# A four-layer graph network: exponentials of the attention scores written in place into PSUM

**Profiler page.** One profiled execution on the slowest core, in us unless ns is written; L12 is line 12 of the kernel. 1 busy time (PEld: TensorE's weight loads), 2 busy tenths in 40 slices (PEclk: granted clock), 3 DMA queues, 4 the chain that ended last, 5 costly groups with the idle time before them and its releaser, 6 DMA issues.

```text
span 310.3 us, 6452 instructions; the slowest of 8 cores (306.1 to 310.3 us)
## 1 busy us (share of the span) xinstructions
PE 267.5 (86%) x1876; PEld 188.2 (61%) x1876; DVE 250.6 (81%) x821; ACT 220.0 (71%) x645; POOL 147.8 (48%) x309
## 2 busy tenths in 40 slices
PE   7575999999999899999967999987999995586750
PEld 7354777777877677877745654444666664354420
DVE  2678878989898998889888699985898979968772
ACT  2156886778768586765876447788899894779883
POOL 1006050320505214050354757778688875577775
PEclk9779999999999999999999999999999999959795
DMA  7999973000000000000001323342111311125411
GB/s 176 186 329 251 290 157 124 0 2 2 2 0 3 0 3 3 0 2 0 3 0 35 70 48 70 73 69 50 36 34 35 70 36 34 35 39 100 136 69 69
DMA packets 31171, 20.47 MB, mean 66 GB/s; under 512 B 26144, under 2 KB 27296, under 8 KB 30752
## 3 DMA queue, kind: packets, MB, share of 16 engines
q1 hardware_dynamic: 31136, 20.06, 27.7%
HBM read 11.67 MB, written 2.10 MB: 44 GB/s over the span
## 4 chain that ended last, share of the span: by engine, by line
PE 33%; DVE 30%; POOLq 15%; issue 9%; ACT 6%; POOL 4%; DMA 2%; SPq 0%; DVEq 0%
PE bank L86 18%; DVE a_prob L521 8%; POOLq L821 6%; POOLq L816 6%; ACT a_prob L392 6%; PE bank L723 3%; POOLq L823 3%; POOL n_shift L824 3%; DVE a_negmax L509 3%; PE bank L1253 2%; PE bank L696 2%; DVE a_weight L517 2%; PE bank L1259 2%; DMA a_w_raw<-in_w_qkv 2%; PE bank L685 2%
## 5 line engine op out<-in xcount | busy, mean ns | idle before, releaser
L392 ACT ACTIVATE a_prob<-bank,a_negmax 128x128 f32<-128x128 f32 x128 | 45.1, 377 | 22.5 <-DVE a_negmax L509 22.5
L326 POOL TENSOR_TENSOR a_gate<-a_exp_adj,s_adj 128x256 f32<-128x256 f32 x8 | 6.3, 790 | 83.9 <-ACT a_exp_adj L386 61.2
L86 PE MATMUL bank<-a_xt_hi,a_w_hi 128*128 128x256 f16 x128 | 36.3, 283 | 3.9 <-DVE a_w_lo L566 3.9
L521 DVE SCALAR_TENSOR_TENSOR a_prob<-a_prob,a_weight,a_gate 128x128 f32<-128x128 f32 x128 | 37.9, 358 | 1.1
L86 PE MATMUL bank<-a_xt_hi,a_w_lo 128*128 128x256 f16 x128 | 36.2, 283 | 0.0
L86 PE MATMUL bank<-a_xt_lo,a_w_hi 128*128 128x256 f16 x128 | 36.1, 282 | 0.0
L817 POOL TENSOR_TENSOR n_rstd<-n_veps,s_minus_half 128x1 f32<-128x1 f32 x48 | 29.5, 615 | 7.1 <-issue 0.4
L723 PE MATMUL bank<-a_w_out,a_ctx_t 128*128 128x256 f32 x128 | 30.8, 383 | 0.0
L829 ACT ACTIVATE s_x<-n_y,n_shift,n_rstd 128x256 f32<-128x256 f32 x47 | 27.9, 596 | 3.7 <-POOL n_shift L824 3.6
L338 POOL TENSOR_TENSOR a_rstd<-a_veps,s_minus_half 128x1 f32<-128x1 f32 x16 | 10.0, 627 | 37.5 <-DVE a_veps L536 37.3
L392 ACT ACTIVATION_READ_ACCUMULATOR a_prob<-bank,a_negmax 128x1 f32 x128 | 27.7, 216 | 0.0
(11 more groups left out here) (198 smaller groups left out, 819.1 us busy)
## 6 DMA issues: line engine op xcount, KB each, us to landing
a_xt<-in_xt SPq DMA_DIRECT2D x8, 256.0 KB, 15.2
s_x<-in_x SPq DMA_DIRECT2D x2, 1024.0 KB, 16.6
result<-s_x SPq DMA_DIRECT2D x7, 256.0 KB, 2.3
a_w_raw<-in_w_qkv SPq DMA_DIRECT2D x3, 512.0 KB, 6.2
s_adj_t<-in_adj_t SPq DMA_DIRECT2D x1, 1024.0 KB, 22.1
s_adj<-in_adj SPq DMA_DIRECT2D x1, 896.0 KB, 16.7
a_w_out<-in_w_out SPq DMA_DIRECT2D x1, 512.0 KB, 14.5
b_w_in<-in_w SPq DMA_DIRECT2D x1, 512.0 KB, 20.9
```

The source lines that it names most:

```text
L86: last = nc.tensor.matmul(dst, left[a][kt], right[b][kt], start=i == 0, stop=i == len(passes) - 1)
L392: last = nc.scalar.activation(self.prob[s][:, c, :], self.ps_score[s][:, c * N:(c + 1) * N], ACT.Exp, bias=self.negmax[s][:, c:c + 1], acc ...
L521: last = nc.vector.scalar_tensor_tensor(out=self.prob[s][:, c, :], in0=self.prob[s][:, c, :], scalar=self.weight[s][:, c:c + 1], in1=self. ...
```

**Old kernel.**

- time, median of 3 runs (lowest to highest): 313.63 us (312.3 to 313.98)
- the profiled execution: its time, span of its slowest core: 312.06 us, 310.3 us
- busy on the slowest core: TensorE, VectorE, ScalarE, GpSimd: 86%, 81%, 71%, 48% of the span
- chain that ended last: TensorE, VectorE, ScalarE: 33%, 30%, 6% of the span
- exponentials, L392: 128 activations; 128 reads of the accumulator: 45.1 us busy; 27.7 us busy
- weighing, L521: 128 operations: 37.9 us busy
- VectorE idle ahead of the weights (L516), ended by the exponentials: 12.7 us

**Computes.**

```python
qkv = (x @ W_qkv).reshape(B, N, HEADS, 3, DIM_HEAD)           # B=128, N=128, 8 heads of 64
dots = jnp.einsum('bhid,bhjd->bhij', q, k) * scale
dots = jnp.where(m2, dots, -big)
attn = jax.nn.softmax(dots, axis=-1) * LA
attn = attn + LG * adj + LD * jnp.exp(-dist)
out = jnp.einsum('bhij,bhjd->bhid', attn, v)
...
return out @ W_out + b_out
...
x = _layernorm(x + _L0_gnn_ref(x, nodemask, adj, adj, L0_gnn_W_qkv, L0_gnn_W_out, L0_gnn_b_out), axis=-1)
```

**Change tried.** The exponentials go back to the place their scores came from, in the PSUM bank, and the weighing reads them there and writes its result to `prob[s]` in SBUF as before. Three waits of TensorE, ahead of its next writes to the two banks, are on the semaphore of the weighing (`attn`) in place of that of the exponentials (`exp_done`).

```diff
@@ exp_scores
         for c in range(HEAD_PAIRS):
-            last = nc.scalar.activation(self.prob[s][:, c, :], self.ps_score[s][:, c * N:(c + 1) * N], ACT.Exp,
+            block = self.ps_score[s][:, c * N:(c + 1) * N]
+            last = nc.scalar.activation(block, block, ACT.Exp,
                                         bias=self.negmax[s][:, c:c + 1], accum_out=self.rowsum[s][:, c:c + 1])
@@ weigh
-            last = nc.vector.scalar_tensor_tensor(out=self.prob[s][:, c, :], in0=self.prob[s][:, c, :], scalar=self.weight[s][:, c:c + 1],
+            last = nc.vector.scalar_tensor_tensor(out=self.prob[s][:, c, :], in0=self.ps_score[s][:, c * N:(c + 1) * N], scalar=self.weight[s][:, c:c + 1],
                                                   in1=self.gate[m % 2][:, gg, :], op0=ALU.mult, op1=ALU.add)
@@ score
-        wait(pe, self.exp_done, 2 * g)
+        wait(pe, self.attn, 2 * g)
@@ Layer1.tensor
             if g == 1:
-                pe.wait_ge(self.layer0.exp_done, 2 * G)
+                pe.wait_ge(self.layer0.attn, 2 * G)
...
             if old == 0:
                 pe.wait_ge(self.sh.adj_t_loaded, 16)
-                pe.wait_ge(self.layer0.exp_done, 2 * G)
+                pe.wait_ge(self.layer0.attn, 2 * G)
```

**Forecast.** For some ten first-layer graphs the chain runs through VectorE nearly without a break, and once per graph through ScalarE; TensorE paces before. VectorE loss 0.5 - collision 0.7 - ScalarE 0.8 = -1.0 us, about 312.6 us, range 309.5 to 315.5.

**After the run.** New time over old: 0.9951, so close to no change.

The median of 21 runs each is 311.49 us for the kernel after and 313.64 us for the kernel before; the ratio is 0.9951, with a 95% interval of 0.9929 to 0.9973, so the kernel is about half a per cent (1.5 us) faster. The ratio leaves out the executions in a slower state, such as all those of 317 us and more, which the medians contain, so it is not the quotient of the medians. The profiled execution after took 312.56 us, with a span of 310.8 us on its slowest core. That span is no shorter than the 310.3 us of before: one execution's slowest core varies by more than the effect, so the effect has to be read from the stretch in which the change acts. Much of that variation lies ahead of the stretch: the first row maxima began 23.5 us from the start on the earliest core of either trace, and 27.0 us (before) and 27.6 us (after) on the slowest one.

The account below looks back on a forecast made before the run.

Parts of the forecast that it names:

- the two outcomes held likeliest: Whole kernel's time: within 0.5% of before, chance 0.43, and faster by over 0.5%, chance 0.40.
- The collision term: First-layer weighing on VectorE: with one SBUF input fewer, the collision with GpSimd may vanish; at even odds 0.7 us gained.
- The ScalarE term: First-layer exponentials writing a bank: 20 ns shorter step each, 4 x 10 x 20 ns = 0.8 us gained.
- The VectorE term: First-layer weighing reading a bank: 6 ns slower each, 8 operations x 10 graphs, at most 0.5 us lost.
- The waits: TensorE's three exchanged waits add nothing: the next graph's scores already stand behind transposes that wait for the same weighing.
- the strongest way to a slower kernel: ScalarE stalls reading and writing one bank: 100 ns per exponential, with VectorE's loss 4.5 us, about 318 us; no own chance.

**Why the prediction was right in sum, and wrong in its parts.**

The prediction was 312.6 us, 1.0 us under the median of before; the kernel took 311.49 us against 313.64. The direction was right and the time lay in the range; the ratio of 0.9951 falls on the border between the two outcomes held likeliest, within 0.5% and faster by more. But of the three terms of the sum only one carried it. That the sum came near is in part luck: a gain of 0.8 us from ScalarE and a loss of 0.5 from VectorE were both wrong and left 0.3 us of gain between them, near the 0.16 us that the traces show outside the collision.

**The main cause.** In one graph of the first layer GpSimd's two-input instructions (sums of biases) coincided with the weighing, which took both of its tensors from SBUF. Two of its weighing instructions took about 0.8 and 1.36 us in place of 0.35 on every core. With the first input in PSUM they took 0.34 us each, and the graph, from its row maxima to the next graph's, 10.34 in place of 10.99 us. Reading the bank alone, with the exponentials written to SBUF as before, gave the whole of it (10.35 us for the graph, 311.6 us in all, ratio 0.9954 to the kernel before, which had a median of 313.2 us in the same series). Moving GpSimd's sums away in the unchanged kernel gave as much (9.90 us for the graph, 311.5 us in all, ratio 0.996).

**The collision term** was a gain of 1.4 us, if GpSimd's hold on the weighing vanished, at even odds, so 0.7. It did vanish, but not all of the time came back: the next instruction, a normalisation that reads and writes SBUF, ran into the same GpSimd instruction and took 1.24 in place of 0.40 us. So 1.48 us (2.61 to 1.13) were freed and 0.84 taken again: 0.64 us net. The even odds hid a certain gain of half the size. The step that was missing was to look at what VectorE does next while GpSimd is still busy.

**The ScalarE term**, a gain of 0.8 us from 20 ns at each of 40 exponentials that write a bank, was wrong. The activation did get shorter, 376 to 348 ns in the median, by about what was guessed; the guess itself was half the difference of two rows that differ in function too (a Relu from a bank, an Exp from SBUF), so they don't show what the place alone is worth. And the prediction took a shorter instruction for a shorter step from one exponential to the next. The starts in the traces, each with its accumulator read between, show the step. Before:

```profile
109.07 0.37 ACT L392 ACTIVATE a_prob<-bank,a_negmax 128x128 f32<-128x128 f32 x1 [0.43 <-DVE a_negmax L509]
109.34 0.19 ACT L392 ACTIVATION_READ_ACCUMULATOR a_prob<-bank,a_negmax 128x1 f32 x1
109.43 0.36 ACT L392 ACTIVATE a_prob<-bank,a_negmax 128x128 f32<-128x128 f32 x1
...
109.77 0.37 ACT L392 ACTIVATE a_prob<-bank,a_negmax 128x128 f32<-128x128 f32 x1
```

And after:

```profile
108.89 0.34 ACT L393 ACTIVATE bank<-bank,a_negmax 128x128 f32<-128x128 f32 x1 [0.44 <-DVE a_negmax L510]
109.15 0.19 ACT L393 ACTIVATION_READ_ACCUMULATOR bank<-bank,a_negmax 128x1 f32 x1
109.24 0.33 ACT L393 ACTIVATE bank<-bank,a_negmax 128x128 f32<-128x128 f32 x1
...
109.58 0.34 ACT L393 ACTIVATE bank<-bank,a_negmax 128x128 f32<-128x128 f32 x1
```

In both they lie 0.34 to 0.36 us apart, and over all cores the median step was 342 ns after and 343 before: what became shorter is the end that overlaps the accumulator read. With the exponentials in the bank and the weighing reading another tile in SBUF the kernel took 313.1 us, ratio 1.0009. The Trainium skill, page "ScalarE: Activation LUTs", section "Step-by-step: what each stage is for", says that an activation's output reaches PSUM faster than SBUF. The duration agrees (28 ns less); by the step and by this run that was worth nothing on the chain.

**The VectorE term** had the wrong sign. A loss of at most 0.5 us was forecast, taken from an operation of the fourth layer that reads a bank (350 ns, against 344 for the weighing from SBUF). The weighing from the bank is shorter by 4 ns (342 against 346 in the median), and starts every 259 in place of 263 ns. Eight of them per graph make 0.03 us, which is what three of the seven other graphs of the stretch became shorter by; the other four gained 0.015 us or less.

**The waits** of TensorE, put on the weighing in place of the exponentials, added nothing that can be told, as forecast. VectorE's idle time ahead of the row maxima was 1.4 us before and 2.1 after on the two slowest cores, but it ranges from 0.2 to 2.0 and from 0.2 to 2.1 us over the cores of each trace, and the graphs behind the collision, where VectorE sets the pace, kept or shortened their times. The stall of an activation that reads and writes one bank, the strongest way to a slower kernel, did not occur: the step between exponentials stayed at 342 ns.

**What stays open.** The traces place 0.81 us (0.88 when the graphs paced by TensorE are counted too, in the median of the cores); the timing says 1.5 us, with an interval of 0.8 to 2.2. So whether anything beyond the traced gain is real isn't shown. The part behind the last weighing is 139.8 us after and 140.3 before, but the eight cores of one trace spread there by 0.7 to 0.9 us (standard deviation), so that difference isn't settled.

**What to carry to other kernels.**

Look for rare, long instances of a cheap instruction (maximum against median), and lay the other engine's timeline beside them before costing a change by its mean: here two instances in 128 were four fifths of the gain that the trace shows (0.65 of 0.81 us). An input moved from SBUF to PSUM frees VectorE from GpSimd for that instruction only, so ask which instruction meets the same GpSimd work next. It can be as good to move GpSimd's work to a stretch that another engine bounds: here that alone took 1.07 us out of the traced stretch, and the change 0.81. A shorter duration counts only if the next start comes earlier.

**What was not expected of the hardware.**

- A VectorE operation of 128x128 fp32 with a second SBUF input was no slower with its first input in PSUM: 342 against 346 ns.
- GpSimd's own instruction can be the one that takes longer: with the sums of biases moved earlier, the second of them (L1131) took 0.99 in place of 0.73 us beside a VectorE operation from SBUF to SBUF (b_w_hi<-b_w_in), and then VectorE's a_xt_lo, with two SBUF inputs, took 1.10 in place of 0.75 us beside it. Both lay where TensorE sets the pace.
- Not every GpSimd instruction that reads SBUF holds up a two-input VectorE one for its whole length: before, the weighing on core 0 began 0.96 us into a GpSimd instruction with one SBUF input, of 1.93 us (L1340), and took 351 ns; a profile's spans of GpSimd are rough, though. What sets the end of the hold wasn't tried.
